# Layer-1 softmax stages of a decoder kernel: queries turned ahead of a four-lane mix, normalised x one batch later behind the row maximum

## The diff under test

In both stages TensorE transposes the next batch's queries before the mix instead of after it, behind the first of the two exponentials (which reads the bank that they are written to). The mix waits for both exponentials; in the cross attention it goes over all four lanes within a group, instead of over two lanes for all groups and then the other two. VectorE does `norm_x` (in the cross attention the normalisation and the row statistics of x, in the causal stage the statistics alone) one batch later, directly behind `row_max`. The loop has two batches in front of it instead of one.

```diff
--- before.py
+++ after.py
@@ -1760,13 +1760,14 @@
 
 def over_pairs_ahead(eng, n, far, body):
 
-    body(0, 0, True, far)
-    pairs = (n - 1 - far) // 2
-    with eng.Fori(0, pairs) as i:
-        body(2 * i + 1, 1, False, far)
-        body(2 * i + 2, 0, False, far)
-    for b in range(2 * pairs + 1, n):
-        body(b, b % 2, False, min(far, n - 1 - b))
+    body(0, 0, 0, far)
+    body(1, 1, 1, far)
+    pairs = (n - 2 - far) // 2
+    with eng.Fori(1, pairs + 1) as i:
+        body(2 * i, 0, 2, far)
+        body(2 * i + 1, 1, 2, far)
+    for b in range(2 * pairs + 2, n):
+        body(b, b % 2, 2, min(far, n - 1 - b))
 
 
 def layer1_cross(nc, G):
@@ -1894,7 +1895,7 @@
                 if causal and b:
                     head_gains(b - 1)
 
-            def body(b, par, first, left):
+            def body(b, par, age, left):
                 if left >= 1 and not causal:
                     take_ctx(b + 1)
                 v_out(b)
@@ -1904,7 +1905,7 @@
                     if left >= LEAD:
                         head_gains(b + LEAD)
                 else:
-                    if not first:
+                    if age:
                         rsqrt_var(b - 1)
                     residual(b)
 
@@ -1990,21 +1991,16 @@
 
             def mix(b):
                 pe.wait_ge(s.v_ready, b + 1)
-                pe.wait_ge(s.exped, 2 * (b + 1) - 1)
+                pe.wait_ge(s.exped, 2 * (b + 1))
                 if causal:
                     for n in range(GROUP):
-                        if n == GROUP // 2:
-                            pe.wait_ge(s.exped, 2 * (b + 1))
                         mm = pe.matmul(cols_ps[lane(n), 0, :], v_aug[:, n, :], probs[:, n].rearrange("p c t -> p (c t)"),
                                        start=True, stop=True, skip_group_check=True)
                 else:
-                    for half in range(2):
-                        if half:
-                            pe.wait_ge(s.exped, 2 * (b + 1))
-                        for c in range(GROUPS):
-                            for n in (2 * half, 2 * half + 1):
-                                mm = pe.matmul(cols_ps[lane(n), 0, c * P:(c + 1) * P], v_aug[:, n * GROUPS + c, :], probs[:, n, c, :],
-                                               start=True, stop=True, skip_group_check=True)
+                    for c in range(GROUPS):
+                        for n in range(GROUP):
+                            mm = pe.matmul(cols_ps[lane(n), 0, c * P:(c + 1) * P], v_aug[:, n * GROUPS + c, :], probs[:, n, c, :],
+                                           start=True, stop=True, skip_group_check=True)
                 mm.then_inc(s.mixed, 1)
 
             def turn_back(b):
@@ -2028,31 +2024,34 @@
             queries(0, 0)
             keys(0, 0)
 
-            def body(b, par, first, left):
+            def body(b, par, age, left):
                 if left >= LEAD:
                     pe.wait_ge(s.xT_ready, b + LEAD + 1)
                     pe.wait_ge(s.taken if causal else s.qk_ready, b + LEAD)
                 score(b, par)
-                if not first:
+                if left >= 1:
+                    if age:
+                        pe.wait_ge(s.exped, 2 * b - 1)
+                    queries(b + 1, 1 - par)
+                if age:
                     mix(b - 1)
                 if left >= 1:
-                    queries(b + 1, 1 - par)
                     keys(b + 1, 1 - par)
-                if not first:
+                if age:
                     turn_back(b - 1)
                 turn_shifted(b, par)
                 if left >= LEAD:
                     project(b + LEAD)
                 if left >= LEAD + 1:
                     turn_x(b + LEAD + 1)
-                if not first:
+                if age:
                     turn_o(b - 1)
                     out_project(b - 1)
                 if left >= 1:
                     pe.wait_ge(s.qT_ready, b + 2)
                     pe.wait_ge(s.kT_ready if causal else s.v_new, b + 2)
                 score_turned(b, par)
-                if not first:
+                if age:
                     pe.wait_ge(s.r_ready, b)
 
             over_pairs_ahead(pe, NB, FAR, body)
@@ -2220,11 +2219,13 @@
                     q_bias(b, b % 2)
                 keys_out(0, 0)
 
-            def body(b, par, first, left):
+            def body(b, par, age, left):
                 row_max(b, par)
+                if age == 2:
+                    norm_x(b - 2)
                 if left >= 1 and not causal:
                     keys_out(b + 1, 1 - par)
-                if not first:
+                if age:
                     normalise(b - 1)
                 if left >= 2:
                     if causal:
@@ -2233,14 +2234,13 @@
                         q_bias(b + 2, par)
                 if left >= LEAD and causal:
                     take(b + LEAD)
-                if not first:
+                if age:
                     residual(b - 1)
                 if left >= LEAD and causal:
                     rotate(b + LEAD)
-                if not first:
-                    norm_x(b - 1)
 
             over_pairs_ahead(dve, NB, FAR, body)
+            norm_x(NB - 2)
             normalise(NB - 1)
             residual(NB - 1)
             norm_x(NB - 1)
```

## The program it belongs to

```python
def _layernorm(x, axis=-1, eps=1e-05):
    ...
x = _layernorm(x + _L0_attn_ref(...))
x = _layernorm(x + _L0_xattn_ref(...))
x = _layernorm(x + _L0_ffn_ref(...))
x = _layernorm(x + _L1_attn_ref(...))
x = _layernorm(x + _L1_xattn_ref(x, ctx_1024, ctx_1024, ...))
x = _layernorm(x + _L1_ffn_ref(x, ...))

def _L1_xattn_ref(query, key, value, ...):      # C = 128, H = 16 heads of D = 8, 77 keys
    Q = (query @ Wq.T + bq).reshape(B, Nq, H, D).transpose(0, 2, 1, 3)
    K = (key @ Wk.T + bk).reshape(B, Nkv, H, D).transpose(0, 2, 1, 3)
    V = (value @ Wv.T + bv).reshape(B, Nkv, H, D).transpose(0, 2, 1, 3)
    scores = jnp.einsum('bhqd,bhkd->bhqk', Q, K) * SCALE
    scores = scores / temperature
    attn = jax.nn.softmax(scores, axis=-1)
    out = jnp.einsum('bhqk,bhkd->bhqd', attn, V)
    out = out.transpose(0, 2, 1, 3).reshape(B, Nq, C)
    return out @ Wo.T + bo

def attention(x, wq, wk, wv, wo, q_gain, k_gain):   # first half of _L1_ffn_ref, H = 16, HKV = 4, HD = 8
    ...
    q = rope(rms_norm(q) * q_gain[None, :, None, None])
    k = rope(rms_norm(k) * k_gain[None, :, None, None])
    ...
    scores = jnp.einsum('bhqd,bhkd->bhqk', q, k) / math.sqrt(HD)
    mask = jnp.tril(jnp.ones((Tt, Tt), bool))
    att = jax.nn.softmax(jnp.where(mask, scores, NEG), axis=-1)
    y = jnp.einsum('bhqk,bhkd->bhqd', att, v)
    return y.transpose(0, 2, 1, 3).reshape(Bt, Tt, DIM) @ wo.T
```

## The kernel as it stood

| | |
|---|---|
| median of 3 runs | 2518.71 us |
| lowest and highest | 2511.47, 2520.09 us |
| profiled execution | 2510.82 us, its span 2508.7 us |
| granted TensorE clock, mean | 0.948 |
| busy share | PE 84%, PEld 61%, DVE 60%, ACT 39%, POOL 22% |
| cross attention, mix matmuls | 1837.8 to 2095.0 us of the span |

### Profiler output for the unedited kernel

The page is one execution under the profiler, slowest core; times in us unless marked ns, Lnnn a source line. Parts: engine busy times, 40 slices in busy tenths (PEclk is TensorE's granted clock), DMA queues, the critical chain, the costliest instruction groups (busy, mean ns, idle before and its releaser), DMA issues. The chain is left out here.

```text
span 2508.7 us, 65534 instructions
## 1 busy us (share of the span) xinstructions
PE 2101.0 (84%) x25504; PEld 1518.6 (61%) x25504; DVE 1516.5 (60%) x4151; ACT 979.0 (39%) x2091; POOL 560.6 (22%) x1068
## 2 busy tenths in 40 slices
PE   4877787778799999943875999999989995999967
PEld 2545554555588888842754777777778873454535
DVE  3888888888555555521265666666644553666636
ACT  1444444444344444400112444444344452444422
POOL 1211121112111111123041111111122224555512
PEclk9999999999899999956987999999989996999989
DMA  4000000000000000012360000000000000000000
GB/s 160 0 0 0 0 0 0 0 0 0 1 0 0 0 0 0 0 52 67 95 175 1 0 0 0 0 0 0 1 1 0 0 0 1 0 0 0 1 1 34
DMA packets 32667, 36.97 MB, mean 15 GB/s; under 512 B 9419, under 2 KB 22388, under 8 KB 32360
## 3 DMA queue, kind: packets, MB, share of 16 engines
q1 hardware_dynamic: 30568, 32.28, 3.9%
q0 software_dynamic: 2048, 4.00, 0.6%
HBM read 27.03 MB, written 9.44 MB: 15 GB/s over the span
## 5 line engine op out<-in xcount | busy, mean ns | idle before, releaser
L488 ACT ACTIVATE a_probs<-a_scores,a_nmax 128x128 f32<-128x128 f32 x512 | 146.5, 371 | 226.3 <-DVE a_nmax L585 223.9
L976 DVE RECIPROCAL x_rden<-x_den 128x256 f32<-128x256 f32 x64 | 112.2, 1753 | 81.8 <-ACT x_den L939 81.8
L1715 DVE RECIPROCAL t_rden<-t_den 128x256 f32<-128x256 f32 x64 | 111.9, 1749 | 54.0 <-ACT t_den L1677 54.0
L324 PE MATMUL a_scores<-a_kT,a_qT 128*128 128x512 f32 x256 | 131.8, 596 | 0.0
L1516 POOL TENSOR_TENSOR t_rstd<-t_mv,g_consts 128x1 f32<-128x1 f32 x32 | 33.5, 1048 | 399.8 <-DVE t_mv L1730 399.8
L1885 POOL TENSOR_TENSOR f_gain<-f_gain,g_consts 128x20 f32<-128x20 f32 x32 | 114.1, 3566 | 2.5
L2180 DVE TENSOR_REDUCE f_q_pad<-f_rows_ps 128x16 f32<-128x2048 f32 x32 | 73.4, 2293 | 62.8 <-PE f_rows_ps L1964 62.8
L2086 ACT ACTIVATE f_probs<-f_cols_ps 128x1024 f32<-128x1024 f32 x64 | 62.0, 1021 | 82.1 <-PE f_cols_ps L1982 82.1
L585 DVE TENSOR_REDUCE a_nmax<-a_scores 128x4 f32<-128x512 f32 x128 | 87.6, 684 | 3.1 <-PE a_scores L324 1.5
L2086 ACT ACTIVATE x_probs<-x_cols_ps 77x1024 f32<-77x1024 f32 x64 | 61.8, 1015 | 52.8 <-PE x_cols_ps L1987 52.8
L1670 ACT ACTIVATE t_w_a<-t_score_ps 128x1024 f32<-128x1024 f32 x64 | 65.6, 1025 | 40.6 <-PE t_score_ps L1577 40.2
(11 more groups left out here) (432 smaller groups left out, 5715.0 us busy)
## 6 DMA issues: line engine op xcount, KB each, us to landing
m_w<-in_m_w SPq DMA_DIRECT2D x16, 256.0 KB
expert_slots<-m_zero SPq DMA_DIRECT2D x8, 320.0 KB
m_tok<-expert_slots SPq DMA_DIRECT2D x8, 320.0 KB
expert_results<-m_res SPq DMA_DIRECT2D x8, 320.0 KB, 2.5
g_x<-in_x SPq DMA_DIRECT2D x4, 512.0 KB, 6.2
m_fc_mix<-in_f_fc_mix SPq DMA_DIRECT2D x8, 256.0 KB
m_pj_mix<-in_f_pj_mix SPq DMA_DIRECT2D x8, 256.0 KB
m_pj_s<-in_f_pj_s SPq DMA_DIRECT2D x8, 256.0 KB
```

The lines of the kernel that those rows point to most:

```text
L324: pe.matmul(scores[g % 2][:], qT[:, g, :], kT[:, g], start=False, stop=True, skip_group_check=True).then_inc(scored[g], 1)
L488: last = act.activation(probs[:, g, j, :], scores[g % 2][:, j, :], ACT.Exp, bias=nmax[:, g, j:j + 1])
L976: dve.reciprocal(rden[:, PAIR * u:PAIR * (u + 1), :], den[:, PAIR * u:PAIR * (u + 1), :]).then_inc(inverted[u], 1)
L1715: dve.reciprocal(rden[:, PAIR * h:PAIR * (h + 1), :], den[:, PAIR * h:PAIR * (h + 1), :]).then_inc(inverted[h], 1)
```

## Expected

In cross attention a loop of waits, not a full TensorE or VectorE, was taken to set the period. Gaining 11 us there and losing 5 us in the causal stage gave 6 us less: 2510 us, range 2499 to 2521.

## Timing with the edit

The edit hardly moved the run time (+0.26%).

The change made the kernel slower: median 2521.86 us of 22 runs (2513.66 to 2536.23), against 2515.84 us (2510.31 to 2525.26) before in 22 runs. The ratio is 1.0026, with a 95% interval of 1.0016 to 1.0036. The profiled execution took 2520.89 us, its span is 2518.9 us; before it was 2508.7.

A forecast was written before the change was run, and what follows sets the result against it.

The forecast's parts named there:

- the cross attention's gain reaches the end: Cross attention: 0.35 us a batch over 32 batches counted in full as 11 us off the kernel's time, an unwritten step.
- the causal term: Causal stage: queries ahead of a mix that did not wait lengthen the loop by 0.15 us a batch, 5 us in all.
- The case with the highest chance: Whole kernel: time within 0.5% of before, chance 0.62, against 0.28 faster and 0.10 slower by over 0.5%.
- the queries' time leaves the loop: Cross attention: queries move into the wait for the exponentials, saving their 0.39 us less about 0.05, 0.35 us a batch.
- the 0.27 us of idle time ahead of the shifted queries: Causal stage: this wait for the row maximum absorbs part of the 0.39 us push; 0.12 us enters the loop.
- the reciprocal: Causal stage: VectorE's reciprocal starts later, behind the statistics and later transposes, costing perhaps another 0.03 us.
- The statistics behind the row maximum: VectorE: earlier row maximum changes nothing in cross attention; in the causal stage statistics help delay the reciprocal, perhaps 0.03 us.
- The strongest way to the other side: Cross attention: four-lane mix takes 1.98 us, losing 0.5 us a batch net, about 2540 us in all; no own chance given.
- The starting point: Whole kernel: the median before stands high among its runs; the profiled run took 2510.8 us, so the forecast starts lower.

## Looking back

### Why the prediction was wrong

The prediction was 2510 us in a range of 2499 to 2521 us, as the sum of 11 us won in the cross attention and 5 us lost in the causal stage. The kernel took 2521.86 us, 0.9 us above that range and 0.26% more than before (interval 0.16% to 0.36%).

**The main cause of the measured outcome is the causal stage.** There the queries were put ahead of a mix that had nothing to wait for. With that part of the change alone the kernel was 0.33% slower (interval 0.20% to 0.47%), which is 8.3 us; its period went from 8.57 to 8.87 us. The cross attention's part alone came to a ratio of 0.9993 (0.9975 to 1.0011), so its gain covers 1.8 us of this, and not even that for sure. Together, 8.3 - 1.8 = 6.5 us, they give the 0.26% of the whole change.

**Two steps of the prediction failed, and both to the same side.** The larger is that the cross attention's gain reaches the end: 11 us were forecast, the loop gained 8.3 us, and about 2 came in the time of the kernel, because TensorE ran longer at the lower of its two clocks, 1.2 instead of 2.4 GHz. The smaller is the size of the causal term, 5 us forecast and about 8 measured. The case with the highest chance, within 0.5%, is the one that came, but with a loss in place of the gain.

- **Cross attention: the queries' time leaves the loop, 0.35 us a batch.** The mechanism was right and the size nearly: the period fell from 8.247 to 7.961 us, by 0.29 us, and 29 periods by 8.3 us. The four-lane mix took 1.08 us where 1.11 was assumed, but it started 0.11 us behind the end of the exponentials where 0.05 was assumed. The Trainium skill, in "TensorE: Matmul & The Clock Gate", section "Part 3: Packing small matmuls — row/col tiling", states that small matmuls in different tiles of the array run at the same time; the trace agrees: the same 16 matmuls over four lanes take 1.08 us instead of the 1.98 us of the two-lane form, of which only about 0.1 us was a wait.
- **Cross attention: the gain reaches the end. This step failed, and it was never written down.** The sum took TensorE's clock as unchanged. With the cross order alone, the mean granted clock over 12 runs was 0.9436, against 0.9467 over the 35 runs of before beside them and 0.9483 with the causal order alone. That the clock took the gain is seen where runs of equal clock are compared: at 0.946 the kernel with the cross order alone took 2505.3 us (mean of four runs) and the kernel before 2515.8 us (seven runs), at 0.944 it was 2514.0 and 2519.5 us (three runs each). One traced execution of each kernel shows where the time goes in the cross attention. The ends of the stage are the time from the first transpose to the second scores of batch 1 and from those of batch 30 to the last output projection:

| cross attention order of TensorE | 29 loop periods, us | both ends of the stage, us | granted clock, 1815 to 2145 us |
|---|---|---|---|
| old: kernel before | 239.15 | 35.81 | 0.90 |
| old: causal part of the change alone | 239.07 | 35.84 | 0.90 |
| old: the same, with the mix's waits ahead of the queries | 239.17 | 35.81 | 0.90 |
| old: only VectorE's norm_x moved, one batch later | 239.07 | 39.39 | 0.89 |
| new: the whole change | 230.88 | 42.71 | 0.88 |
| new: cross part alone | 232.47 | 39.17 | 0.88 |
| new: cross part alone, old mix in the last two batches | 240.53 | 35.69 | 0.87 |
| new: cross part alone, queries turned twice | 231.69 | 40.79 | 0.89 |

Up to 1815 us the clock is 0.95 in all eight. None of the four traces with the old order has a fall of the clock in the loop. In the whole change the loop has none either, and the ends, which were not in the sum at all, take 6.9 us more than before. With the old mix in the last two batches the ends are as before, and falls in the loop take the gain; the longest, from 1872 to about 1889 us, begins right behind a mix and makes batches of 10.33 and 12.19 us. Part of the loss at the ends is chance: with norm_x alone moved TensorE's order is the old one, and they took 3.6 us more than before. How much the whole mix adds at the stage's end was not settled.

- **What brings the falls is not shown.** The changed loop is the idler one: in the 150 us from 1920 TensorE was busy for 132.3 us after the whole change and for 139.0 us before. When the wait ahead of the mix was filled with a second turning of the queries, it was busy for 138.8 us, the ratio was 0.9977 (0.9963 to 0.9990) where without the filling it was 0.9993, and the slowest run took 2514.03 instead of 2526.18 us. This speaks for the idle time as the reason, but the intervals overlap. The Trainium skill, in "TensorE: Matmul & The Clock Gate", section "HAM oscillation — how this bites in real kernels", describes a loop whose waits for DMA bring TensorE back to the lower clock in every turn. The traces agree with it only in that a waiting loop lost clock: here the waits are for ScalarE and short, 0.29 and 0.35 us in the batch in which the clock fell, and most batches had no fall.
- **Causal stage: 0.15 us a batch. The direction was right, the term was half of what it should be.** It measured 0.31 us. The queries push the mix back by 0.59 us, not by 0.39: TensorE's weight loads of the queries take 0.42 us and 0.17 us of idle time follow before the mix's first weights. That gap is not the price of the semaphore waits: with them moved ahead of the queries it stayed 0.17 us. The turning back of the mix's output moved by 0.57 us; the 0.27 us of idle time ahead of the shifted queries absorbed its share as forecast, so these came 0.26 us later instead of 0.12. ScalarE's copy of them starts 0.31 us later and the output projection 0.33 us later. Whether the last 0.05 to 0.07 us come from the shifted queries' own transposes and copies or from the reciprocal, which came 0.57 us later, was not separated; the prediction had put the reciprocal at 0.03 us.
- **The statistics behind the row maximum.** They cost nothing that can be measured: with norm_x moved alone the ratio was 0.9993 (0.9980 to 1.0006). After the change the reciprocal waits for the transposes, which end after the statistics.
- **The strongest way to the other side was a four-lane mix as slow as the two-lane one.** It did not occur; the mix took 1.08 us. The kernel got slower by another way.
- **The starting point.** The forecast took the time before as lower than its first three runs; this was right, the median of 22 runs is 2515.84 us, and no part of the miss comes from it.

### What to carry to other kernels

Put work into a wait only where the stage has that wait: the same reordering won 0.29 us a batch in the stage whose mix waited for the exponentials and lost 0.31 us in the one whose mix did not. When the loop of waits gets shorter and TensorE idler, look at the granted clock over several runs, not only at one clean period: one fall of 17 us made two batches 10.33 and 12.19 us long instead of 7.96, and these 6.6 us are what 23 shorter periods had gained. And count the step between two sorts of TensorE work by starts of weight loads, as the trace has them, not by the length of the work that moves.

### What the runs showed of the hardware

- With the new cross order and the old mix in the last two batches, the granted clock fell to 1.2 GHz inside the loop, in a batch whose waits of TensorE ahead of the queries and the mix were 0.29 and 0.35 us at full clock, and the next batch took 12.19 us instead of 7.96 us. What brought the fall was not shown.
- Turning the queries a second time, 0.42 us of weight loads a batch, did not slow the kernel: its ratio to the kernel before was 0.9977 (0.9963 to 0.9990), and 0.9993 (0.9975 to 1.0011) without the duplicated work.
- In the causal stage, between the full-width weight loads of the queries' transposes and the 32-column loads of the mix lie 0.17 us in which no weights are loaded, with or without waits between the two. Between two full-width runs, such as the turning back and the shifted queries, there is no such gap (2242.21 + 0.42 us against 2242.60 us). That the change of width is the reason was not tested.
